# Cross attention on one core: ScalarE's exponentials placed around the shared bank's copies, maxima turned by an fp32r product, one column less in the value product

## The diff under test

A column of zeros next to the column of ones leaves the right operand of the value and Gram product (138 columns become 137). The maxima's parts are stored as fp32r and turned by an ordinary product with an fp32r identity instead of an fp32 transpose. On ScalarE, the exponentials of a unit can be issued in two halves: in the steps of K_TRANSPOSED and TILES01 (steps 1 and 6) one half goes before the bank piece and one after it; in the step of Q2 (step 9) the exponentials go first, then the bank piece, then the copy of the turned maxima. The other steps keep their order.

```diff
@@ -44,7 +44,7 @@
 QUAD = 2 * DH
 UNITS = PAIRS
 ALL = B * UNITS
-ZW = N_IP + 2 + DH
+ZW = N_IP + 1 + DH
 BLK = ZW + T + ZW
 YW = ZW + T
 CP = KC * P
@@ -92,6 +92,7 @@
         cvhi, cvlo = sb("cvhi", [P, KE, T_ALL + C], f32r), sb("cvlo", [P, KE, T_ALL + C], f32r)
         chi, clo = cvhi[:, :, 0:T_ALL], sb("clo", [P, KE, T], f32r)
         ident, ones = sb("ident", [P, P]), sb("ones", [P, P])
+        ident_r = sb("ident_r", [P, P], f32r)
         headmask = sb("headmask", [P, 2])
         ipmask = sb("ipmask", [H * N_IP, C])
         smask = sb("smask", [P, QB])
@@ -126,7 +127,7 @@
         vbd = [sb(f"vbd{i}", [H * N_IP, 2, C], f32r) for i in range(2)]
 
         nm = sb("nm", [P, 2, QB, 2, HALF])
-        nm_parts = sb("nm_parts", [P, 2, QB, NM_ROWS])
+        nm_parts = sb("nm_parts", [P, 2, QB, NM_ROWS], f32r)
         nmT = [sb(f"nmT{i}", [NM_ROWS, S], f32r) for i in range(2)]
         prob = sb("prob", [P, UNITS, QB * 2, T])
         probT = sb("probT", [T, 2, 2, S])
@@ -499,7 +500,8 @@
                 pe.wait_ge(nm_split, 2 * b + g + 1)
                 wait(pe, probT_ready, UNITS * b + HALF * g + HALF - 7)
                 for q in range(QB):
-                    last = tr(stP[0:NM_ROWS, q * P:(q + 1) * P], nm_parts[:, g, q, :], ident[:])
+                    last = mm(stP[0:NM_ROWS, q * P:(q + 1) * P], nm_parts[:, g, q, :], ident_r[:],
+                              start=True, stop=True)
                 last.then_inc(nm_mm, 1)
 
             def scores_transposed(b, u):
@@ -658,21 +660,27 @@
                 act.wait_ge(x_in[0], 16)
                 copy(xhi[:], xT[0][:]).then_inc(x_high, 1)
 
+            def exp_half(b, u, q):
+
+                if not is_unit(b, u):
+                    return
+                sc = scoresP[u % 2][:, 0:2 * QB * T_ALL].rearrange("p (k t) -> p k t", t=T_ALL)
+                if q == 0:
+                    act.wait_ge(max_done, UNITS * b + u + 1)
+                    wait(act, yp_done, UNITS * (b - 1) + u + 1)
+                    if u == 0:
+                        wait(act, fused_done, b - 2)
+                    copy(heads_of(sip[b % 3], u),
+                         sc[:, :, T:T_ALL].rearrange("p (q h) n -> p q h n", q=QB))
+                for h in range(2):
+                    last = nc.scalar.activation(prob[:, u, 2 * q + h, :], sc[:, 2 * q + h, 0:T], ACT.Exp,
+                                                bias=nm[:, u // HALF, q, h, u % HALF:u % HALF + 1])
+                if q == QB - 1:
+                    last.then_inc(exp_done, 1)
+
             def exp_unit(b, u):
-
-                if not is_unit(b, u):
-                    return
-                act.wait_ge(max_done, UNITS * b + u + 1)
-                wait(act, yp_done, UNITS * (b - 1) + u + 1)
-                if u == 0:
-                    wait(act, fused_done, b - 2)
-                sc = scoresP[u % 2][:, 0:2 * QB * T_ALL].rearrange("p (k t) -> p k t", t=T_ALL)
-                copy(heads_of(sip[b % 3], u),
-                     sc[:, :, T:T_ALL].rearrange("p (q h) n -> p q h n", q=QB))
-                for k in range(2 * QB):
-                    last = nc.scalar.activation(prob[:, u, k, :], sc[:, k, 0:T], ACT.Exp,
-                                                bias=nm[:, u // HALF, k // 2, k % 2, u % HALF:u % HALF + 1])
-                last.then_inc(exp_done, 1)
+                for q in range(QB):
+                    exp_half(b, u, q)
 
             def max_rows(b, g):
                 if not is_batch(b):
@@ -718,20 +726,29 @@
             for first in FIRST_PIECES[2:]:
                 bank_piece(*first)
             exp_unit(0, 0)
-            BEFORE_EXP = (K_TRANSPOSED, PIP, TILE2, TILES01, Q2)
+            BEFORE_EXP, AMID_EXP = (PIP, TILE2), (K_TRANSPOSED, TILES01)
 
             for b in PASSES:
                 for s in range(UNITS):
                     piece, off = PIECES[s]
-                    if piece in BEFORE_EXP:
+                    if piece in AMID_EXP:
+                        exp_half(*unit(b, s + 1), 0)
                         bank_piece(piece, b + off)
-                    if s % HALF == HALF - 1:
-                        max_rows(b, s // HALF)
-                    exp_unit(*unit(b, s + 1))
-                    if s == 8:
-                        roots(b - 1)
-                    if piece not in BEFORE_EXP:
+                        exp_half(*unit(b, s + 1), 1)
+                    elif piece == Q2:
+                        exp_unit(*unit(b, s + 1))
                         bank_piece(piece, b + off)
+                        max_rows(b, 1)
+                    else:
+                        if piece in BEFORE_EXP:
+                            bank_piece(piece, b + off)
+                        if piece == PIP:
+                            max_rows(b, 0)
+                        exp_unit(*unit(b, s + 1))
+                        if s == 8:
+                            roots(b - 1)
+                        if piece not in BEFORE_EXP:
+                            bank_piece(piece, b + off)
                     exp_transposed(*unit(b, s - 6))
                     if s == 9:
                         ip_exp(b - 1)
@@ -752,7 +769,6 @@
                 for i in range(2):
                     for r in range(2):
                         v.memset(rhs[i][:, :, r * YW + N_IP:r * YW + N_IP + 1], 1.0)
-                        v.memset(rhs[i][:, :, r * YW + N_IP + 1:r * YW + N_IP + 2], 0.0)
 
                 v.memset(Wolo[BIAS_ROWS, 2, :].bitcast(f32), 0.0)
                 v.memset(oTlo[BIAS_ROWS, 2, :].bitcast(f32), 1.0).then_inc(preset, 1)
@@ -795,6 +811,7 @@
             def ip_diagonal():
                 dve.wait_ge(ip_power, 2)
                 dve.wait_ge(ident_in, 16)
+                v.tensor_copy(ident_r[:], ident[:])
                 v.tensor_scalar(diag[:, 0, :], ident[:], ipnorm[:], None, ALU.mult).then_inc(ip_diag, 1)
 
             def split_wv():
@@ -836,13 +853,13 @@
                     return
                 dve.wait_ge(max_done, UNITS * b + HALF * (g + 1))
                 wait(dve, nm_mm, 2 * (b - 1) + g + 1)
-                v.tensor_copy(nm_half(g, 0).bitcast(f32r), nm[:, g]).then_inc(nm_high, 1)
+                v.tensor_copy(nm_half(g, 0), nm[:, g]).then_inc(nm_high, 1)
 
             def max_low(b, g):
                 if not is_batch(b):
                     return
                 dve.wait_ge(nm_high, 2 * b + g + 1)
-                v.tensor_tensor(nm_half(g, 1).bitcast(f32r), nm[:, g], nm_half(g, 0), ALU.subtract
+                v.tensor_tensor(nm_half(g, 1), nm[:, g], nm_half(g, 0).bitcast(f32), ALU.subtract
                                 ).then_inc(nm_split, 1)
 
             def y_times_p(b, u):
```

More of the change, by code:

```diff
@@ L659, in split_first_x, with exp_unit @@
                 copy(xhi[:], xT[0][:]).then_inc(x_high, 1)
-            def exp_unit(b, u):
+            def exp_half(b, u, q):
                 if not is_unit(b, u):
                     return
-                act.wait_ge(max_done, UNITS * b + u + 1)
-                wait(act, yp_done, UNITS * (b - 1) + u + 1)
-                if u == 0:
-                    wait(act, fused_done, b - 2)
                 sc = scoresP[u % 2][:, 0:2 * QB * T_ALL].rearrange("p (k t) -> p k t", t=T_ALL)
-                copy(heads_of(sip[b % 3], u),
-                     sc[:, :, T:T_ALL].rearrange("p (q h) n -> p q h n", q=QB))
-                for k in range(2 * QB):
-                    last = nc.scalar.activation(prob[:, u, k, :], sc[:, k, 0:T], ACT.Exp,
-                                                bias=nm[:, u // HALF, k // 2, k % 2, u % HALF:u % HALF + 1])
-                last.then_inc(exp_done, 1)
+                if q == 0:
[10 more added lines that the diff above has]
+                    last.then_inc(exp_done, 1)
+            def exp_unit(b, u):
+                for q in range(QB):
+                    exp_half(b, u, q)
             def max_rows(b, g):
```

## The program it belongs to

```python
q   = heads(x @ W_q);  k_t, v_t = heads(text @ W_k), heads(text @ W_v)
probs_t  = softmax(einsum('bhsd,bhtd->bhst', q, k_t) * attn_scale)
text_out = einsum('bhst,bhtd->bhsd', probs_t, v_t)
k_ip, v_ip = heads(ip @ W_k_ip), heads(ip @ W_v_ip)
qsem  = l2norm(einsum('bhst,bte->bhse', probs_t, text))
sem   = einsum('bhse,bne->bhsn', qsem, l2norm(ip))
fused = einsum('bhsd,bhnd->bhsn', q, k_ip) * attn_scale + 0.5 * sem
ip_out = einsum('bhsn,bhnd->bhsd', softmax(fused) * spatial_mask, v_ip)
out = (text_out + ip_out) @ W_out + b_out + x
```

## The kernel as it stood

| | before |
|---|---|
| median of 3 runs | 905.73 us |
| profiled execution | 905.13 us, span 903.4 us, granted TensorE clock 0.986 |
| TensorE busy | 867.0 us (96%) |
| VectorE busy | 744.9 us (82%) |
| ScalarE busy | 714.5 us (79%) |
| GpSimd busy | 532.2 us (59%) |
| chain that ended last, by engine | PE 92%, ACT 3%, DVE 2% |

### One profiled run, no edit

The page is one execution under the profiler, slowest core; times in us unless marked ns, Lnnn a source line. Parts: engine busy times, 40 slices in busy tenths (PEclk is TensorE's granted clock), DMA queues, the critical chain, the costliest instruction groups (busy, mean ns, idle before and its releaser), DMA issues.

```text
span 903.4 us, 24664 instructions
## 1 busy us (share of the span) xinstructions
PE 867.0 (96%) x6634; PEld 835.9 (93%) x6634; DVE 744.9 (82%) x3878; ACT 714.5 (79%) x2637; POOL 532.2 (59%) x646
## 2 busy tenths in 40 slices
PE   5689999999999999999999999999999999999995
PEld 4588999999999999999999999999999999999984
DVE  4378788888888888888888888888888888889883
ACT  4578788888888888888888888888888888888851
POOL 7846557765555776555577655557765555775210
PEclk9999999999999999999999999999999999999995
DMA  7544454545445454544455444444545445544310
GB/s 275 143 134 132 104 136 127 140 133 138 125 121 140 128 143 134 133 129 123 130 143 136 135 130 132 123 132 139 139 134 132 129 125 132 138 110 107 95 51 29
DMA packets 71258, 116.50 MB, mean 129 GB/s; under 512 B 15360, under 2 KB 45520, under 8 KB 71120
## 3 DMA queue, kind: packets, MB, share of 16 engines
q1 hardware_dynamic: 70592, 114.75, 46.8%
q10 hardware_dynamic: 528, 0.17, 0.1%
HBM read 41.79 MB, written 10.81 MB: 58 GB/s over the span
## 4 chain that ended last, share of the span: by engine, by line
PE 92%; ACT 3%; DVE 2%; POOL 1%; issue 1%; DMA 1%; SPq 0%; POOLq 0%; ACTq 0%; DVEq 0%
PE yP L531 32%; PE sharedP L400 18%; PE stP L515 9%; PE scoresP L490 8%; PE sharedP L426 4%; PE sharedP L461 4%; PE sharedP L444 4%; PE sharedP L446 3%; PE sharedP L467 2%; PE sharedP L448 2%; PE sharedP L430 2%; PE stP L502 2%; PE sharedP L436 1%; ACT prob L673 1%; PE sharedP L453 1%
## 5 line engine op out<-in xcount | busy, mean ns | idle before, releaser
L673 ACT ACTIVATE prob<-scoresP,nm 128x116 f32<-128x116 f32 x1280 | 353.8, 370 | 0.0
L531 PE MATMUL yP<-rhs,probT 116*128 116x138 f32 x2560 | 353.7, 280 | 0.0
L531 PEld LDWEIGHTS yP<-rhs,probT 116*128 116x128 f32 x2560 | 323.8, 189 | 1.7 <-issue 0.3
L859 DVE SCALAR_TENSOR_TENSOR yp<-yP,prob 128x116 f32<-128x116 f32 x1280 | 277.0, 271 | 28.2 <-PE yP L531 27.8
L826 DVE TENSOR_REDUCE nm<-scoresP 128x4 f32<-128x464 f32 x320 | 202.6, 634 | 51.0 <-PE scoresP L490 50.9
L689 ACT ACTIVATE probT<-stP 116x512 f32<-116x512 f32 x320 | 193.4, 604 | 16.0 <-PE stP L515 16.0
L490 PE MATMUL scoresP<-ks,qs 96*128 96x240 f32 x640 | 135.4, 293 | 7.2 <-ACT prob L673 7.2
L515 PE MATMUL stP<-qs,ks 100*116 100x256 f32 x640 | 138.3, 297 | 0.8 <-ACT probT L689 0.7
L1100 POOL TENSOR_TENSOR clo<-cT,cvhi 128x464 fp32r<-128x464 f32 x32 | 37.8, 1181 | 133.2 <-DVE fsh L941 133.0
L490 PEld LDWEIGHTS scoresP<-ks,qs 96*128 96x128 f32 x640 | 101.3, 191 | 9.6 <-ACT prob L673 5.6
L859 DVE DVE_READ_ACCUMULATOR yp<-yP,prob 128x1 f32 x1280 | 103.8, 81 | 0.0
(11 more groups left out here) (141 smaller groups left out, 1817.6 us busy)
## 6 DMA issues: line engine op xcount, KB each, us to landing
xT<-in_xt SPq DMA_DIRECT2D x32, 384.0 KB, 3.3
qs<-qhi SPq DMA_DIRECT2D x128, 96.0 KB, 2.1
ks<-kdhi SPq DMA_DIRECT2D x128, 90.0 KB, 2.1
xn_both<-in_x SPq DMA_DIRECT2D x32, 320.0 KB, 3.2
out_y<-y_both SPq DMA_DIRECT2D x32, 320.0 KB, 2.6
qs<-qhi SPq DMA_DIRECT2D x128, 64.0 KB, 2.0
cT<-in_ctxt SPq DMA_DIRECT2D x32, 240.0 KB, 3.8
ks<-kdhi SPq DMA_DIRECT2D x128, 60.0 KB, 2.0
```

Of the source, the lines that this page charges most:

```text
L531: last = mm(yP[u % 2][:, q, h * YW:(h + 1) * YW], probT[:, u % 2, h, q * P:(q + 1) * P], rhs[b % 2][:, PAIR_AT[u], h * ZW:h * ZW + YW], st ...
L673: last = nc.scalar.activation(prob[:, u, k, :], sc[:, k, 0:T], ACT.Exp, bias=nm[:, u // HALF, k // 2, k % 2, u % HALF:u % HALF + 1])
L859: last = v.scalar_tensor_tensor(yp[:, 2 * q + h, :], yP[u % 2][:, q, at:at + T], 1.0, prob[:, u, 2 * q + h, :], ALU.mult, ALU.mult, accum_ ...
```

## A guess before measuring

TensorE, in its fixed order, was taken to bound the kernel. 906 us plus 13 for the longer wait in step 9, minus 5 for cheaper products, with some wait absorbed later, gave 911 us, range 898 to 920.

## Timing with the edit

Run time went up by 2.0%.

The changed kernel took 923.09 us (median of 6 runs, 920.19 to 924.37) against 904.66 us before (6 runs, 902.28 to 906.81): a ratio of 1.020, 95% interval 1.0176 to 1.0224, so it is about 2% slower. The forecast was 911 us with a range of 898 to 920: it had the side, and the measured time lies above the range.

What follows compares the result with a forecast made beforehand.

Steps and rivals of the forecast that it cites:

- TensorE bounds the kernel, and idle time of ScalarE pays only where TensorE waits for it: Whole pass: TensorE's order is fixed, with only short waits; taking ScalarE's idle time pays only where TensorE waits for it.
- In the last step TensorE needs the copy of the turned maxima at once, and the exponentials ahead of it can't start before the row maximum ends: Step 9: transposed scores wait for the turned maxima's copy, without slack; exponentials can't start before 398.3.
- The Q2 copies and the maxima's copy then end 0.43 us later, 0.3 to 0.5 us a pass, 13 us in all: Step 9: these copies end near 400.3 instead of 399.87; TensorE loses 0.3 to 0.5 us a pass, about 13 in 32.
- The moves of steps 1 and 6 only fill idle time: Steps 1 and 6: half an exponential block fits into idle time, 0.63 us before a copy; TensorE is not released earlier.
- The narrower product and the turning give back 5 us: Value products and turning: a column less saves 2 us, fp32r turning 3 us, counting only the first half's 0.1 us.
- Later waits might shrink by as much: Steps after step 9: ScalarE runs ahead, so TensorE's later waits shrink as much as this one grows; then about 899 us.

## Looking back

### Why the prediction was right in its side and in step 9, and wrong in step 1 and in size

The forecast was 911 us, 898 to 920; the changed kernel took 923.1. The main cause is ScalarE's order in two of the ten steps of a pass, 1 and 9: a block of exponentials that waits for a row maximum was put in front of copies that TensorE needs sooner. In step 9 alone, this order made the kernel before 18.7 us slower (922.2 against 903.5 us). With step 9 put back in the changed kernel, it stayed at 923.2 us, since the half of an exponential block that stands in front of step 1's copies then made TensorE wait instead; with both put back it took 902.6 us, against 904.0 us for the kernel before on that chip.

- *TensorE bounds the kernel, and idle time of ScalarE pays only where TensorE waits for it.* Right. The changed kernel fills ScalarE's idle time in step 6 (0.63 us before the copy, none after), and the changed kernel with only that split left of the new order took 902.6 us, no faster than with ScalarE's whole order put back (900.6 us, on another chip; a pass takes 26.28 and 26.29 us).
- *In the last step TensorE needs the copy of the turned maxima at once, and the exponentials ahead of it can't start before the row maximum ends.* Right. ScalarE stood still 0.64 us for that maximum, and TensorE's wait for the copy rose from nothing that the page showed to 17.3 us in all.
- *The Q2 copies and the maxima's copy then end 0.43 us later, 0.3 to 0.5 us a pass, 13 us in all.* This term failed by its size. ScalarE was free of the exponentials where forecast, 0.82 us after the start of that step's scores product (0.81 forecast). But from the start of the first Q2 copy to the end of the maxima's copy there are 1.13 us, and the sum had put 0.95. The trace of before had the figure already: 398.74 to 399.87 is 1.13 us for the same three copies in a row. With it the delay is 0.6 us. Put into the kernel before alone, this order delayed the transposed scores by 0.63 us (1.57 us after the value products began, 0.94 before), lengthened a pass by 0.54 us and cost 18.7 us, where 13 were forecast.
- *The moves of steps 1 and 6 only fill idle time.* Right for step 6, wrong for step 1, which was put at nothing from a row of step 6 alone. The forecast looked at whether the copy is released earlier, and not at what the half block in front of it waits for: a row maximum that VectorE does behind 2.0 us of image probabilities. In the changed kernel, with step 9's wait in front of it, this cost about 4.7 us (918.4 us with step 1 put back alone); with step 9 put back, step 1's split makes the difference between 923.2 and 902.6 us. With the maximum done first on VectorE, step 1 split and step 9 put back, the kernel took 904.1 us instead of 923.2.
- *The narrower product and the turning give back 5 us.* Too much; the changed kernel with only these two left took 900.6 against 903.5 us, 2.9 us. If the column is worth the 2 us of the forecast (6 ns in 10 steps and 32 passes), about 1 us is left for the turning where 3 were forecast. The trace fits this: the turning is 0.1 us shorter in both of its steps, but in step 4 the time from it to the transposed scores fell only from 1.07 to 1.04 us.
- *Later waits might shrink by as much.* They shrank by about 0.1 us a pass with step 9's order alone (0.63 us longer in the step, 0.54 in the pass).

The two waits do not add up: against the pass of 26.29 us with ScalarE's whole order put back, step 9's order costs 0.54 us where step 1 is put back (26.83), step 1's split costs 0.73 where step 9 is put back (27.02), and both together 0.69 (26.98). The traces show how one hides the other. When TensorE stands still in step 9, VectorE catches up, and the maximum of step 1 is ready at 412.84, before the K_TRANSPOSED products end (413.05). When it doesn't, the maximum ends at 410.94, after these products (410.52). That the changed kernel and the one with step 9 put back both come to 923 us is a coincidence as far as the runs show.

A value product is recorded as two instructions, and the eight of a step start (1.10 - 0.28) / 7 = 0.117 us apart in the kernel before. The Trainium skill (FP8 and Floating Point Precision, TensorE Precision Notes) states that a true FP32 product makes 4 passes through the array; the trace agrees, as 0.234 us for one product is near 4 times 138 columns at 2.4 GHz, 0.230 us, the level that the granted clock of 1.00 means in this stretch. So a dropped column can be worth little more than the column's share.

### What to carry to other kernels

Before a block is moved ahead of a copy, ask for both ends: when the block's own input is ready (here a maximum on a third engine), and which engine waits for the copy behind it. Price what is pushed back by the distance from its first start to its last end in the trace (1.13 us for three copies here, where 0.95 was put). A wait that is taken away may have hidden another (0.54 and 0.73 us a pass apart, 0.69 together), so undo the suspected moves one at a time and together.

### What was not expected of the hardware

Three short ScalarE copies out of PSUM in a row (two of 64x256, one of 20x256) started 0.38 and 0.39 us apart, although the two 64x256 copies of step 5 start 0.27 us apart in the same trace; why they differ stays open.

In the profiled run of the changed kernel the granted clock of TensorE stood at 0.50 of full speed, the level of 1.2 GHz, from 44 to 52 us, while the pipeline was filling and TensorE stood still between groups; eight products of the image values took 4.63 us there, 2.42 in the profile of before, where the clock stood at 1.00 in these 8 us, and the first value product came at 55.3 instead of 53.0 us. With step 9 put back the clock from 36 to 56 us was 0.83 (0.66 in the changed kernel, 0.91 before), and the time was the same 923 us. The fill's 3.1 us are not the clock alone: the same block of sixteen projection products starts at 67.7 to 68.5 us in all three traces with step 9's new order, at clocks of 0.66 to 0.83 from 36 to 56 us, and at 64.2 to 65.5 in the five with the old order, at 0.83 to 0.91. In the three, TensorE waits 1.25 to 1.30 us for the copy of the maxima near 60 us, and in the others not. How much of the 3.1 us either has stays open.
